# Number-dependent loads as gathers from GpSimd, masked products transposed by VectorE, factors B laid out by sample

## The chip, the cores and the metric

The kernel runs on one core of a Trainium2 chip. The metric is the device time of one execution in microseconds (us). A profile of one further execution of the same program stands beside it; its times count from the first instruction (the span). Engines: TensorE (PE, with its weight loads as PEld), VectorE (DVE), ScalarE (ACT), GpSimd (POOL), SyncE (SP), and 16 DMA engines that all queues share.

## The reference

`x` is (128, 32, 512): 128 samples of 32 rows of 512 floats. Two integer vectors of length 128 choose per sample an adapter (of 16) and a mixing matrix (of 16).

```python
# _L0_cond_ref, with R = 16 adapters of RANK = 16, F = 1376, H = 512, SCALE = 0.5
def lora_add(base, inp, A, B):
    Ab = A[layer_idx][lora_indices]          # one adapter per sample
    Bb = B[layer_idx][lora_indices]
    t = jnp.einsum('bri,bni->bnr', Ab, inp)
    return base + jnp.einsum('bor,bnr->bno', Bb, t) * SCALE
gate = lora_add(jnp.einsum('bnh,fh->bnf', x, W_gate), x, A_gate, B_gate)
up = lora_add(jnp.einsum('bnh,fh->bnf', x, W_up), x, A_up, B_up)
act = jax.nn.silu(gate) * up
down = lora_add(jnp.einsum('bnf,hf->bnh', act, W_down), act, A_down, B_down)
# and around it
x = x + down
x = x + jnp.einsum('bct,bcd->bdt', x, weights[condition])   # 32x32 matrix per sample
```

## The kernel before, in words

The rows are cut into 32 tiles of 128 rows, four samples (`SAMPLES`) of 32 rows each. The large weights are loaded once and stay in SBUF. Every fp32 operand of a matmul is split into a rounded part `hi` (ScalarE copies it to fp32r) and the rest `lo` (VectorE subtracts), and a product is three matmuls: hi x hi, hi x lo, lo x hi.

The adapter factors A (16 columns per sample, 64 for the four samples) are put beside the weights, so that the dense matmuls compute T = x A of all four adapters for all 128 rows. `t_mask` (VectorE, L693) multiplies T by the mask `own`, which keeps for each row the 16 columns of its own sample and scales by 0.5, and writes it twice side by side (`twice`), since the factor B has a hi and a lo part in the contraction: 2 x 64 = 128 columns. `t_transpose` (TensorE, L831) turns this with two transposes, one for gate and one for up, into the PSUM bank `t_bank`; `t_t` splits the result into `tt_hi` and `tt_lo`; `adapt(tile, j, g)` (L864) adds T^T against `b_gu`. For the down-projection the same is done with `td_mask`, `td_transpose` (L915), `td_t` and `adapt_down` (L921). In `b_gu` and `b_dn` half of the 128 partitions holds the hi part of the four samples' B and the other half the lo part; which half depends on the tile's parity (`b_half`). `b_raw` holds the raw B of two tiles, 64 partitions each, with gate, up and down in one row of 2F + H = 3,264 floats.

SP issues every DMA in an order written out by hand. The adapter numbers are in `idx`; SP reads each with `value_load` into a register and issues one DMA per sample: four for A (`load_a`), four for B (`load_b`, 16 partitions each), four for the 32x32 mixing blocks (`load_mix`). The activations are turned by VectorE in 32x32 blocks (`turn`, into `blocks`), written to DRAM by `put` and read back by `get` in the turned order (`at_raw`, in `stage`), and split by `act_t` on ScalarE and VectorE for the down matmuls (`down`). A batch b is 3 or 4 chunks of 128 columns; batch 2 of tile i-1 is used in the step of tile i.

TensorE's order in one step of the loop (`step`, L952): `dense(i,0,0)`, `dense(i,0,1)`, `down(i-1,1)`, `dense(i,1,0)`, `t_transpose(i)`, `down(i-1,2)` chunks 0 to 2, `adapt(i,0,0)`, the last chunk, `adapt(i,0,1)`, `adapt(i,1,0)`, `dense(i,1,1)`, `td_transpose(i-1)`, `adapt(i,1,1)`, `dense(i,2,0)`, `adapt_down(i-1)`, `dense(i,2,1)`, `adapt(i,2,0)`, `adapt(i,2,1)`, `down(i,0)`, `mix(i-1)`. VectorE's and ScalarE's orders are `step` at L769 and L575. In VectorE's, `mul(i,0)`, `turn(i,0)`, `b_slice(i+1,0)`, `a_down(i)`, `mul(i,1)`, `turn(i,1)`, `td_t(i-1)` come behind one another. The first tile (`first_step`) is interleaved with the split of the 35 pieces of weights, which pass through ten staging slots; `w_done` counts them.

Of the kernel before, what the change touches and what calls it, by code (L numbers as in the profile page):

```python
# [38 lines left out]
P = 128  # L39
# [29 lines left out]
def build(nc, x_rows, x_cols, w_gu, w_down, a_all, b_all, w_mix, indices, turned_out, out):  # L69
# [5 lines left out]
    RANK = b_all.shape[1]  # L75
# [13 lines left out]
    BD0 = 2 * F  # L89
    BROW = 2 * F + H  # L90
# [4 lines left out]
    with ExitStack() as ctx:  # L95
# [18 lines left out]
        b_raw = sb("b_raw", [P, BROW])  # L114
# [32 lines left out]
        t_bank = bank("t_bank")  # L147
        tt_ps = t_bank[:, 0:2 * P].rearrange("p (g n) -> p g n", g=2)
        tdt_ps = t_bank[:, 2 * P:3 * P]

        idx_ld = sem("idx_ld")
# [3 lines left out]
        b_ld = [sem(f"b_ld{n}") for n in range(2)]  # L155
# [5 lines left out]
        own_zero = sem("own_zero")  # L161
        own_set = sem("own_set")
        mix_zero = sem("mix_zero")
        w_hi_done = sem("w_hi_done")
# [27 lines left out]
        tt_mm = sem("tt_mm")  # L192
# [3 lines left out]
        tdt_mm = sem("tdt_mm")  # L196
# [23 lines left out]
        slots = [stage[:, n, :] for n in range(4)]  # L220
        at_raw = stage[:, 2:4, :].rearrange("p s (q c j) -> p s q c j", q=QUADS, j=Q)
# [4 lines left out]
        A_PIECES, ACT_PIECES = 18, 10  # L226
# [60 lines left out]
        def _(sp):  # L287
# [6 lines left out]

            def adapters(tile):
                return [sp.value_load(idx[0:1, bass.ds(tile.times(SAMPLES, s), 1)], min_val=0,
                                      max_val=a_all.shape[0] - 1) for s in range(SAMPLES)]

            def load_a(tile, which, first=False):
                if not first:  # L300
                    sp.wait_ge(ad_done, tile.times(1, -1))
                for s in range(SAMPLES):
                    sp.dma_start(a_raw[:, tile.parity, s, :],
                                 a_all[bass.ds(which[s], 1)].rearrange("a p n -> (a p) n")
                                 ).then_inc(a_ld[tile.parity], 16)

            def load_b(tile, which, first=False):
                if not first:
                    sp.wait_ge(bd_done, tile.times(1, -1))
                for s in range(SAMPLES):  # L310
# [5 lines left out]
            def load_mix(tile, first=False):  # L316
                which = [sp.value_load(idx[1:2, bass.ds(tile.times(SAMPLES, s), 1)], min_val=0,
                                       max_val=w_mix.shape[0] - 1) for s in range(SAMPLES)]
                if not first:
                    sp.wait_ge(mix_done, tile.times(1))  # L320
                for s in range(SAMPLES):
# [44 lines left out]
            for n in range(0, 2):  # L366
                load_piece(n)
# [3 lines left out]
            for n in range(2, 12):  # L371
                load_piece(n)
# [682 lines left out]
```

## Time and profile before

| what | value |
|---|---|
| time, median of 3 runs | 950.66 us (949.8 to 951.74) |
| the profiled execution | 951.87 us, span 950.0 us |
| TensorE busy | 930.3 us (98%) |
| VectorE busy | 512.2 us (54%) |
| ScalarE busy | 343.1 us (36%) |
| GpSimd busy | 0.8 us |
| moved by DMA | 125.24 MB, mean 132 GB/s |
| granted TensorE clock, mean | 0.992 |

Busy time counts an instruction from its start to its end, and matmuls overlap; so the distance between the starts of two matmuls, and not their length, says what one costs. Idle time of an engine matters only where another engine waits for it. The time between the span and the execution's own time, 1.87 us, lies around the program.

### The profile page before, as it was taken

Reading aid. Unit: us, or ns where it says so; the run is one execution under the profiler, and the core shown is the slowest. Engines: PE = TensorE matmul, PEld = TensorE weight load, DVE = VectorE, ACT = ScalarE, POOL = GpSimd, SP = SyncE. Lnnn points to the kernel's source line nnn. Section 1 sums busy time; section 2 is a strip of 40 time slices with the busy share of each in tenths; the row PEclk is TensorE's granted clock in tenths of the full one; section 3 lists DMA queues with packets and bytes.
Section 4 is the critical chain, followed back from the end, with each engine's and each line's share of the span. In section 5 each row is a group of like instructions: output and inputs, shape, how many; then the busy total and the mean of one; then the engine's idle time right before and its main releaser. Section 6 shows DMA issues by size and latency. Waiting matters only on the chain.

```text
span 950.0 us, 16509 instructions
## 1 busy us (share of the span) xinstructions
PE 930.3 (98%) x5190; PEld 840.4 (88%) x5190; DVE 512.2 (54%) x837; ACT 343.1 (36%) x581; POOL 0.8 (0%) x7
## 2 busy tenths in 40 slices
PE   7889999999999999999999999999999999999997
PEld 6769889999989999989999989999989999989997
DVE  3845565545655545655545655545655545655543
ACT  4742343333433333433333433333433333433321
POOL 0000000000000000000000000000000000000000
PEclk9799999999999999999999999999999999999999
DMA  8976455556545556545566545566545556545522
GB/s 212 255 141 148 111 134 122 131 133 144 131 121 124 128 135 147 123 125 123 128 133 147 127 121 127 125 135 143 128 123 125 126 134 149 126 119 127 116 63 66
DMA packets 125668, 125.24 MB, mean 132 GB/s; under 512 B 51442, under 2 KB 102132, under 8 KB 123604
## 3 DMA queue, kind: packets, MB, share of 16 engines
q1 hardware_dynamic: 125652, 125.04, 55.7%
q8 instruction: 8, 0.13, 0.1%
q14 instruction: 8, 0.07, 0.0%
HBM read 94.50 MB, written 30.47 MB: 132 GB/s over the span
## 4 chain that ended last, share of the span: by engine, by line
PE 90%; DMA 4%; SPq 3%; DVE 2%; issue 1%; ACT 0%; DVEq 0%; ACTq 0%
PE d_banks L908 28%; PE gu_ps L859 16%; PE gu_ps L856 16%; PE gu_ps L857 16%; PE gu_ps L871 4%; PE gu_ps L873 4%; DMA turned<-blocks 1%; DMA b_raw<-in_b_all 1%; DMA stage<-in_w_down 1%; PE d_banks L927 1%; PE d_banks L929 1%; PE mix_ps L940 1%; PE mix_ps L939 1%; PE mix_ps L941 1%; PE t_bank L836 1%
## 5 line engine op out<-in xcount | busy, mean ns | idle before, releaser
L856 PE MATMUL gu_ps<-wgu_hi,xt_hi 128*128 128x480 f32 x768 | 292.9, 381 | 1.8 <-DVE wgu_lo L622 1.1
L859 PE MATMUL gu_ps<-wgu_hi,xt_lo 128*128 128x480 f32 x768 | 292.7, 381 | 0.0
L857 PE MATMUL gu_ps<-wgu_lo,xt_hi 128*128 128x480 f32 x768 | 292.2, 380 | 0.0
L856 PEld LDWEIGHTS gu_ps<-wgu_hi,xt_hi 128*128 128x128 f32 x768 | 144.9, 189 | 24.8 <-DVE wgu_lo L622 2.2
L859 PEld LDWEIGHTS gu_ps<-wgu_hi,xt_lo 128*128 128x128 f32 x768 | 144.7, 188 | 22.8
L857 PEld LDWEIGHTS gu_ps<-wgu_lo,xt_hi 128*128 128x128 f32 x768 | 144.9, 189 | 22.4
L908 PE MATMUL d_banks<-wd_hi,at_hi 128*128 128x256 f32 (+2 forms) x704 | 155.0, 301 | 0.6 <-DVE wd_lo L622 0.6
L441 ACT ACTIVATE at_hi<-stage 128x512 fp32r<-128x512 f32 (+1 forms) x92 | 54.8, 596 | 274.1 <-DMA stage<-turned 274.1
L908 PE MATMUL d_banks<-wd_lo,at_hi 128*128 128x256 f32 (+2 forms) x704 | 152.4, 297 | 0.0
L908 PE MATMUL d_banks<-wd_hi,at_lo 128*128 128x256 f32 (+2 forms) x704 | 152.0, 297 | 0.0
L908 PEld LDWEIGHTS d_banks<-wd_hi,at_hi 128*128 128x128 f32 (+1 forms) x704 | 121.5, 190 | 5.2 <-DVE wd_lo L622 0.8
L622 DVE TENSOR_TENSOR b_gu<-b_raw,b_gu 64x960 fp32r<-64x960 f32 (+1 forms) x96 | 106.3, 1109 | 32.7 <-ACT b_gu L441 31.4
L908 PEld LDWEIGHTS d_banks<-wd_hi,at_lo 128*128 128x128 f32 (+1 forms) x704 | 119.4, 190 | 0.0
L908 PEld LDWEIGHTS d_banks<-wd_lo,at_hi 128*128 128x128 f32 (+1 forms) x704 | 119.3, 190 | 0.0
L497 ACT ACTIVATE act_sb<-gu_ps 128x480 f32<-128x480 f32 (+1 forms) x96 | 53.1, 554 | 156.7 <-PE gu_ps L873 156.7
L441 ACT ACTIVATE b_gu<-b_raw 64x960 fp32r<-64x960 f32 (+1 forms) x96 | 92.5, 965 | 13.0 <-PE gu_ps L873 6.7
L622 DVE TENSOR_TENSOR at_lo<-stage,at_hi 128x512 fp32r<-128x512 f32 (+1 forms) x92 | 59.2, 643 | 57.2 <-ACT at_hi L441 56.4
L662 DVE TENSOR_TENSOR act_sb<-gu_ps,act_sb 128x480 f32<-128x480 f32 (+1 forms) x96 | 60.8, 633 | 46.1 <-ACT act_sb L497 40.4
L871 PE MATMUL gu_ps<-b_gu,tt_hi 128*128 128x480 f32 (+1 forms) x192 | 74.5, 388 | 5.9 <-DVE tt_lo L622 5.3
L873 PE MATMUL gu_ps<-b_gu,tt_lo 128*128 128x480 f32 (+1 forms) x192 | 71.7, 374 | 0.0
L671 DVE STREAM_TRANSPOSE blocks<-act_sb 128x512 f32<-128x512 f32 (+1 forms) x92 | 61.3, 667 | 10.5 <-DMA turned<-blocks 1.1
L622 DVE TENSOR_TENSOR tt_lo<-t_bank,tt_hi 128x256 fp32r<-128x256 f32 x32 | 13.6, 424 | 98.6 <-ACT tt_hi L441 98.6
(65 smaller groups left out, 628.6 us busy)
## 6 DMA issues: line engine op xcount, KB each, us to landing
b_raw<-in_b_all SPq DMA_DIRECT2D x128, 204.0 KB, 5.8
a_raw<-in_a_all SPq DMA_DIRECT2D x128, 152.0 KB, 2.4
turned<-blocks SPq DMA_DIRECT2D x61, 256.0 KB, 2.4
stage<-turned SPq DMA_DIRECT2D x244, 64.0 KB, 1.9
xt_raw<-in_x_cols SPq DMA_DIRECT2D x32, 256.0 KB, 6.6
xr<-in_x_rows SPq DMA_DIRECT2D x32, 256.0 KB, 3.5
out<-xr SPq DMA_DIRECT2D x32, 256.0 KB, 6.8
turned<-blocks SPq DMA_DIRECT2D x31, 192.0 KB, 2.4
```

The lines of the kernel that those rows point to most:

```text
L441: return nc.scalar.activation(dst, src, ACT.Copy)
L497: nc.scalar.activation(act_sb[:, gu_cols(j)], gu_out(j, 0), ACT.Silu).then_inc(silu_done, 1)
L622: return nc.vector.tensor_tensor(dst, src, his.bitcast(F32), ALU.subtract)
L662: nc.vector.tensor_tensor(s, gu_out(j, 1), s, ALU.mult).then_inc(mul_done, 1)
L671: nc.vector.transpose(blocks[:, :, 0:n, :].rearrange("p k c j -> p c k j"), act_sb[:, P * k0:P * (k0 + n)].rearrange("p (c k j) -> p c k j ...
L836: last = nc.tensor.transpose(tt_ps[:, g, :], t_own[:, g].rearrange("p d n -> p (d n)"), ident[:])
L856: nc.tensor.matmul(ps, xt_hi[:, p, c, :], w_hi, start=(c == 0), stop=False)
L857: nc.tensor.matmul(ps, xt_hi[:, p, c, :], w_lo, start=False, stop=False)
L859: last = nc.tensor.matmul(ps, xt_lo[:, p, c, :], w_hi, start=False, stop=(j == 0 and c == HC - 1))
L871: nc.tensor.matmul(ps, tt_hi[:, g, :], b_gu[:, g, gu_cols(j)], start=False, stop=False, skip_group_check=(j == 0))
L873: nc.tensor.matmul(ps, tt_lo[:, g, :], b_gu[:, g, gu_cols(j)], start=False, stop=True, skip_group_check=(j == 0)).then_inc(up_mm if g else ...
L908: last = nc.tensor.matmul(d_banks[:, half, 0:cols.stop - cols.start], a[0:r, s, n, :], w[0:r, k, cols], start=(k == 0 and t == 0), stop=(k ...
```

## The change

It has three parts.

1. The loads that depend on the numbers leave SP. The host lays the numbers out per partition (`chosen`), a DMA brings them to `row`, and VectorE turns them into row numbers once (number x rows per matrix + own row). GpSimd then issues indirect DMAs (`gather`), whose row number comes from each partition's entry: four for A, one for B gate and up together (128 partitions, 2F floats each), one for B down (128 partitions, H floats), and one for the mixing blocks into `mix_in`, from which four GpSimd copies of 32x32 fill `mix_raw`. GpSimd's program is a list over all tiles with its own waits.
2. B is laid out by sample: partition = (sample, hi or lo, rank), so each sample's 32 partitions are its 16 ranks twice. Both halves are loaded from DRAM. ScalarE rounds all 128 partitions in place of 64; VectorE's `split_rows` computes `raw * of_lo - rounded` in one three-operand instruction, which leaves -hi in the first 16 rows of a sample and lo in the others; the mask `own` has -0.5 and 0.5 to match. `b_raw` now holds one tile's gate and up; `b_dn` has raw buffers of its own.
3. In this layout the masked product is nonzero only in the 32x32 blocks of a sample's rows against its own 32 columns, so a transpose of 32x32 blocks within their partitions is the whole transpose. VectorE does it (`t_turn`, `td_turn`) into SBUF (`tt_raw`), and TensorE's three transposes of a tile and the bank `t_bank` go. `blocks` moves into `stage`.

```diff
-            def load_b(tile, which, first=False):
-                if not first:
-                    sp.wait_ge(bd_done, tile.times(1, -1))
-                for s in range(SAMPLES):
-                    at = SR * tile.parity + RANK * s
-                    sp.dma_start(b_raw[at:at + RANK, :],
-                                 b_all[bass.ds(which[s], 1)].rearrange("a r n -> (a r) n")
-                                 ).then_inc(b_ld[tile.parity], 16)
...
             t0 = Tile(0, 0)
-            sp.dma_start(idx[:], indices).then_inc(idx_ld, 16)
+            sp.dma_start(row[:], chosen).then_inc(who_ld, 16)
             load_xt(t0, first=True)
-            for n in range(0, 2):
-                load_piece(n)
-            sp.wait_ge(idx_ld, 16)
-            of_t0 = adapters(t0)
-            load_a(t0, of_t0, first=True)
-            for n in range(2, 12):
-                load_piece(n)
-            load_b(t0, of_t0, first=True)
...
+            for n in range(0, GU_PIECES):
                 load_piece(n)
             load_xt(t0 + 1)
...
+            for n in range(GU_PIECES, len(pieces)):
                 load_piece(n)
             load_xt(t0 + 2)
...
         @block.gpsimd
         def _(pool):
+            def gather(to, rows, at, sem):
+                return nc.gpsimd.indirect_dma_start(to, None, rows, bass.IndirectOffsetOnAxis(at, 0)).then_inc(sem, 16)
+
+            def load_a(t):
+
+                if t >= 2:
+                    pool.wait_ge(ad_done, t - 1)
+                for s in range(SAMPLES):
+                    gather(a_raw[:, t % 2, s, :], a_all, row[:, t, s:s + 1], a_ld[t % 2])
+
+            def load_b(t):
+
+                if t >= 1:
+                    pool.wait_ge(b_done, NS * t)
+                gather(b_raw[:], b_all, row[:, t, SAMPLES:SAMPLES + 1], b_ld)
+
+            def load_b_down(t):
+                if t >= 2:
+                    pool.wait_ge(bd_done, t - 1)
+                gather(b_dn_raw[t % 2][:], bd_all, row[:, t, SAMPLES:SAMPLES + 1], bd_ld[t % 2])
+
+            def load_mix(t):
+                gather(mix_in[:], w_mix, row[:, t, SAMPLES + 1:], mix_ld)
+
+            def set_mix(t):
+                if t >= 1:
+                    pool.wait_ge(mix_done, t)
+                pool.wait_ge(mix_ld, 16 * (t + 1))
+                for s in range(SAMPLES):
+                    rs = slice(ROWS * s, ROWS * (s + 1))
+                    nc.gpsimd.tensor_copy(mix_raw[rs, rs], mix_in[rs, :]).then_inc(mix_set, 1)
+                pool.wait_ge(mix_set, SAMPLES * (t + 1))
...
+            pool.wait_ge(mix_zero, 1)
+            pool.wait_ge(row_done, 3)
+            load_a(0)
+            load_mix(0)
+            set_mix(0)
+            pool.wait_ge(w_done, B_PIECES)
+            load_b(0)
+            load_b_down(0)
+            pool.wait_ge(w_done, A_PIECES)
+            load_a(1)
+            load_b(1)
+            pool.wait_ge(w_done, len(pieces))
+            load_b_down(1)
+            load_a(2)
+            load_b(2)
+            load_b_down(2)
+            for t in range(1, TILES):
+                load_mix(t)
+                set_mix(t)
+                if t + 2 < TILES:
+                    load_a(t + 2)
+                    load_b(t + 2)
+                    load_b_down(t + 2)
...
+            def split_rows(dst, src):
+
+
+                return nc.vector.scalar_tensor_tensor(dst, src, of_lo[:, 0:1], dst.bitcast(F32), ALU.mult,
+                                                      ALU.subtract)
+
             def b_slice(tile, j):
-                half, other = b_half(tile)
                 dve.wait_ge(b_hi_done, tile.times(NS, j + 1))
-                lo(b_gu[other, :, gu_cols(j)],
-                   b_raw[half, 0:2 * F].rearrange("p (g f) -> p g f", g=2)[:, :, gu_cols(j)],
-                   b_gu[half, :, gu_cols(j)]).then_inc(b_done, 1)
+                split_rows(b_gu[:, :, gu_cols(j)], b_raw_cols(j)).then_inc(b_done, 1)
...
+            def t_turn(tile, first=False):
+
+
+                dve.wait_ge(t_done, tile.times(1, 1))
+                if not first:
+                    dve.wait_ge(tt_done, tile.times(1))
+                    dve.wait_ge(tdt_done, tile.times(1, -1))
+                nc.vector.transpose(tt_raw[:].rearrange("p g n -> p (g n)"),
+                                    t_own[:].rearrange("p g s d r -> p (g s d r)")).then_inc(tt_turned, 1)
...
+            def td_turn(tile, last=False):
+                dve.wait_ge(td_done, tile.times(1, 1))
+                dve.wait_ge(tt_done, tile.times(1, 1 if last else 2))
+                nc.vector.transpose(tdt_raw, flat(td_own)).then_inc(tdt_turned, 1)
...
                 mix(i - 1)
                 t_mask(i)
+                t_turn(i)
...
                 t_t(i)
-                td_mask(i - 1, first=second)
+                td_mask(i - 1)
+                td_turn(i - 1)
                 mul(i, 0)
...
                 dense(i, 1, 0, head=head)
-                t_transpose(i, first=head)
...
                 dense(i, 1, 1, head=head)
-                if prev:
-                    td_transpose(i - 1)
                 adapt(i, 1, 1)
```

SP's `step` loses `load_mix`, `adapters`, `load_a` and `load_b` and keeps the rest in its order. A staging area of the program for GpSimd's DMAs is 1024 in place of 512.

## Rows read from the trace of the kernel before

**Rows 1.** The page: busy time by engine, and the chain that ended last.

```profile
PE 930.3 (98%) x5190; PEld 840.4 (88%) x5190; DVE 512.2 (54%) x837; ACT 343.1 (36%) x581; POOL 0.8 (0%) x7
PE 90%; DMA 4%; SPq 3%; DVE 2%; issue 1%; ACT 0%; DVEq 0%; ACTq 0%
```

**Rows 2.** Windows, middle of the run: busy (instructions) by engine, clock, DMA share, GB/s.

```profile
465.00:520.00 55.00, 55.00 (x308) 49.70 (x306) 30.44 (x49) 19.81 (x33) 0.00 (x0) 1.00 0.56 127
```

**Rows 3.** TensorE's waits, whole span: us in total, times, longest.

```profile
PE gu_ps L871 <- DVE tt_lo L622: 5.3, 1, 5.3
PE t_bank L836 <- DVE t_own L699: 4.7, 1, 4.7
```

**Rows 4.** The chain that ended last, in order of time: start, us, what.

```profile
91.67 0.22 PE t_bank L836 x2
91.89 2.42 PE d_banks L908 x18
...
876.35 2.40 PE d_banks L908 x18
...
904.85 2.40 PE d_banks L908 x18
```

**Rows 5.** Timeline of one step, TensorE: start, us, instruction.

```profile
462.98 0.51 PE L908 MATMUL d_banks<-wd_hi,at_hi 128*128 128x256 f32 x2
...
473.01 0.19 PEld L927 LDWEIGHTS d_banks<-b_dn,tdt_hi 128*128 128x128 f32 x1
...
477.19 0.43 PE L908 MATMUL d_banks<-wd_hi,at_hi 128*128 128x256 f32 x2
```

**Rows 6.** The same timeline, ScalarE, VectorE and SP's queue.

```profile
468.13 0.89 ACT L441 ACTIVATE b_gu<-b_raw 64x832 fp32r<-64x832 f32 x1
...
470.10 0.89 DVE L622 TENSOR_TENSOR wd_lo<-a_raw,wd_hi 128x704 fp32r<-128x704 f32 x1
...
472.32 0.25 DVE L622 TENSOR_TENSOR tdt_lo<-t_bank,tdt_hi 128x128 fp32r<-128x128 f32 x1
...
474.93 0.56 DVE L622 TENSOR_TENSOR at_lo<-stage,at_hi 128x384 fp32r<-128x384 f32 x1 [0.26 <-ACT at_hi L441]
...
479.81 1.15 DVE L622 TENSOR_TENSOR b_gu<-b_raw,b_gu 64x960 fp32r<-64x960 f32 x1 [0.20 <-ACT b_gu L441]
...
485.18 1.85 SPq L312 DMA_DIRECT2D b_raw<-in_b_all  x4
...
486.59 0.63 ACT L441 ACTIVATE at_hi<-stage 128x512 fp32r<-128x512 f32 x1 [5.29 <-DMA stage<-turned]
```

**Rows 7.** The page's DMA issues: count, KB each, median us to landing.

```profile
a_raw<-in_a_all SPq DMA_DIRECT2D x128, 152.0 KB, 2.4
```

**Rows 8.** Groups by line and form, VectorE's transposes: busy us, mean ns, idle before.

```profile
L671 DVE STREAM_TRANSPOSE blocks<-act_sb 128x512 f32<-128x512 f32 x61 | 43.4, 711 | 8.1 <-DMA turned<-blocks 1.1
...
L671 DVE STREAM_TRANSPOSE blocks<-act_sb 128x384 f32<-128x384 f32 x31 | 17.9, 579 | 2.4
```

**Rows 9.** Windows, start-up and a stretch of the loop with B loads.

```profile
10.00:15.00 5.00, 4.30 (x21) 3.37 (x20) 3.73 (x7) 3.73 (x8) 0.00 (x0) 1.00 1.03 346
...
488.00:491.00 3.00, 3.00 (x18) 2.70 (x17) 0.54 (x1) 0.00 (x0) 0.00 (x0) 1.00 1.12 139
```

**Rows 10.** Timeline of the start-up, ScalarE, SP's queue and VectorE.

```profile
9.51 0.63 ACT L441 ACTIVATE wgu_hi<-a_raw 128x512 fp32r<-128x512 f32 x1 [3.66 <-DMA a_raw<-in_a_all]
...
23.88 0.90 ACT L441 ACTIVATE b_gu<-b_raw 64x832 fp32r<-64x832 f32 x1 [4.77 <-DMA b_raw<-in_b_all]
...
41.42 1.85 SPq L312 DMA_DIRECT2D b_raw<-in_b_all  x4
...
53.02 0.69 DVE L622 TENSOR_TENSOR wd_lo<-stage,wd_hi 128x512 fp32r<-128x512 f32 x1 [5.86 <-ACT wd_hi L441]
...
60.53 0.48 DVE L699 TENSOR_TENSOR t_own<-gu_ps,own 128x128 f32<-128x128 f32 x2
```

**Rows 11.** The chain that ended last, end of the start-up.

```profile
61.07 0.64 PE t_bank L836 x2
```

More of the change, by code:

```diff
@@ L154, in build @@
         a_ld = [sem(f"a_ld{n}") for n in range(2)]
-        b_ld = [sem(f"b_ld{n}") for n in range(2)]
+        b_ld = sem("b_ld")
+        bd_ld = [sem(f"bd_ld{n}") for n in range(2)]
         mix_ld = sem("mix_ld")
@@ L399, in step @@
                     load_xt(i + 2)
-                load_mix(i)
-                if more:
-                    which = adapters(i + 2)
                 put(i, 0)
@@ L406, in step @@
                 get(i, 1)
-                if more:
-                    load_a(i + 2, which)
                 load_x(i, first=head)
@@ L412, in step @@
                     get(i, 2)
-                if more:
-                    load_b(i + 2, which)
                 store(i - 1)
@@ L740, in first_step @@
                 t_mask(i, first=True)
+                t_turn(i, first=True)
                 b_slice(i, 0)
@@ L822, in _ @@
             act_t_bank(last, 2)
-            td_mask(last)
+            td_mask(last, last=True)
+            td_turn(last, last=True)
             td_t(last)
@@ L830, in _ @@
         def _(pe):
-            def t_transpose(tile, first=False):
-                pe.wait_ge(t_done, tile.times(1, 1))
-                if not first:
-                    pe.wait_ge(tt_done, tile.times(1))
-                for g in range(2):
-                    last = nc.tensor.transpose(tt_ps[:, g, :], t_own[:, g].rearrange("p d n -> p (d n)"),
-                                               ident[:])
-                last.then_inc(tt_mm, 1)
             def dense(tile, j, g, head=False):
@@ L913, in down @@
                         last.then_inc(dn_mm, 1)
-            def td_transpose(tile):
-                pe.wait_ge(td_done, tile.times(1, 1))
-                nc.tensor.transpose(tdt_ps, td_own[:].rearrange("p d n -> p (d n)"), ident[:]
-                                    ).then_inc(tdt_mm, 1)
             def adapt_down(tile):
@@ L943, in last_mix @@
             def last_mix(tile):
[L946 removed]
+                pe.wait_ge(mix_set, tile.times(SAMPLES, SAMPLES))
                 pe.wait_ge(h_done, tile.times(1, 1))
@@ L1033 @@
                            axis=2)
-    b_all = np.concatenate([b.transpose(0, 2, 1) for b in (bg, bu, bd)], axis=2)
+    n_tile = P // x.shape[1]
+    b_all = np.concatenate([b.transpose(0, 2, 1) for b in (bg, bu)], axis=2)
+    by_tile = [given[n].reshape(tiles, n_tile) for n in ("itok_B_2_6", "itok_B_0_15")]
+    chosen = np.concatenate([np.broadcast_to(by_tile[0], (P, tiles, n_tile))]
+                            + [np.repeat(b.T, x.shape[1], axis=0)[:, :, None] for b in by_tile], axis=2)
     arrays = {
```

163 lines of the change are left out of this document (74 added, 89 removed).

## The prediction

> **What bounds the kernel now.** I read the page first, then the chain that ended last, then the windows, the list of waits, and last the timeline of one step of the loop with the start-up. The page gives TensorE 98% of the span and puts 90% of the last chain on it, while VectorE is 54% busy and ScalarE 36% [rows 1]. In the middle of the run TensorE is busy for all of 55 us at the full granted clock, 1.00, with the DMA engines at 0.56 [rows 2]. So in the steady state nothing is waited for, and the time of a tile is the sum of TensorE's own issue steps. Matmul rows overlap, so a step is read from start to start. The same point of the program comes at 876.35 and 904.85: a tile costs 28.50 us [rows 4]. There are 32 tiles. The rest is the start-up, where two waits stand out: 5.3 us for `tt_lo` and 4.7 us for `t_own` [rows 3]. The reader should see two separate accounts: a steady one, where only work taken off TensorE counts, and a start-up one, where data arrives late.
>
> **Account 1: the PE transposes go.** Per tile three disappear. The pair for T holds the chain from 91.67 to 91.89, 0.22 us [rows 4]. The third, of td, is one of the same shape (128x128 against the same identity), so half of that, 0.11. Sum 0.33 us a tile, times 32 = 10.6 us. No other matmul changes shape: the four blocks of factors still fill 128 rows, only in another order.
>
> What replaces them lies on VectorE. A 32x32-block transpose of 512 columns is 711 ns and of 384 columns 579 ns [rows 8], so 1.03 ns a column: about 450 ns for 256 columns and 320 ns for 128, 0.8 us a tile on an engine that idles 46% of the time. What counts is the one tight spot. TensorE loads for `adapt_down` at 473.01 [rows 5]; `tdt_lo`, which it waits for, starts at 472.32 and ends at 472.57 [rows 6]: 0.44 us of slack. TensorE will reach that spot 0.33 earlier, measured from the start of the step. The work ahead of `tdt_lo` starts from a TensorE event (the end of `adapt(i,1,0)`, which starts the second silu), and that comes 0.22 earlier too, so 0.33 us of slack is left. `td_turn` isn't in it: it comes before `mul(i,0)`, far ahead, and costs at most 0.1 there. In it are `b_slice` as a three-operand instruction and `tdt_lo` from SBUF. No row has the three-operand form; its bounds are the two-operand row `b_gu`, 1.15 us at 960 columns [rows 6], and that plus one fixed part of such an instruction, some 0.18 us, which I get by taking 512 columns at 1.03 ns from 711 ns [rows 8]. Either end fits in 0.33, so I take 0. The other consumer on this path, `down(i,0)` at 477.19, needs `at_lo`, which ends at 474.93 + 0.56 = 475.49 [rows 5, 6]: 1.70 of slack, 1.37 after. `t_turn` sits behind `t_mask` and ahead of `act_t(i-1,2)`, where VectorE waits for data anyway.
>
> **Account 2: the loads move to GpSimd.** SP loses 8 value loads and 12 DMA issues a tile (4 A, 4 B, 4 mix); POOL gets 7 gathers, 4 small copies and their waits. No row shows a gather's issue. The lower bound is an SP issue, 1.85 us for four = 0.46 each [rows 6]; the upper is where POOL would set the pace, 28 us over 7 gathers and 4 copies, about 2.5 each. I take 1.2, between, nearer the SP row. Times in the loop, counted from D = 462.98, where `down(i-1,2)` begins [rows 5], and the next one 28.50 on:
> - A for tile t+2 is released by `ad_done`, at 470.10 + 0.89, D+8.0, and is needed behind the `at_hi` of 486.59, D+24 [rows 6]. Even at 2.5 each it has landed by D+8.0 + 10 + 2.4 = D+20.4, with the 2.4 us that an A load takes to land [rows 7].
> - B for t+2 is released by the last `b_slice` of t+1, which ends at 479.81 + 1.15 = 480.96, D+18.0. It is needed where ScalarE takes it at 468.13, one period later, D+33.7 [rows 6]: 15.7 us. It now has 128 rows of 11,008 bytes, 1.41 MB, and `b_dn` 0.26 MB: 1.67 MB for the 0.84 MB of before. The rate for it is bounded by 139 GB/s, in the window where the old B loads run at a DMA share above 1, and 346 GB/s, where weights on 128 partitions load [rows 9]: 12.0 or 4.8 us. I take 250, 6.7 us. By all three it lands in time, at D+18.0 + 1.2 + 12.0 = D+31.2 at worst. Cover in the steady state is whole, so I price it at 0.
> - mix: 4 KB x 4, released at the top of a step and wanted a step later: 0.
>
> What B can disturb is the round trip of `act_t(i-1,2)`. `get(i,2)` was ahead of B in SP's queue; now B is released 2 us before it and shares the engines. Its data is taken by ScalarE at 486.59, `at_lo` is done 1.35 later (487.94), and `down(i-1,2)` begins one period after 462.98, at 491.48 [rows 5, 6]: 3.5 us of slack. If the get has to let all 1.67 MB by at 250 GB/s it is some 3 us late: just hidden.
>
> The old loads put 16 rows of 13 KB each on 16 partitions, and run at 139 GB/s with full engines [rows 9]. 
> **The start-up.** (a) First A: before, it was taken at 9.51 [rows 10]. Now the row numbers are ready at about 3.7 (a 98 KB load, then five small VectorE instructions), four gathers at 1.2 end at 8.5, and with 2 us more, about A's landing [rows 7], it is 10.5: 1.0 late. The weights are no longer held behind SP's value loads. ScalarE splits eight pieces by then + 0.6 + 6 x 0.6, so `w_done` is 8 at about 15.0, and B0 is released there. Issue 1.2, landing 1.5, 1.41 MB at 250 GB/s 5.6: 23.3, where before it was 23.88 [rows 10]. So the 5.3 us wait stays, shortened by 0.5. (b) The second stall, 4.7 us, ends with `t_own` at 60.53 behind a row of VectorE work that began when the last `w_down` pieces came, at 53.02. They were queued behind the 0.84 MB of B for tile 1, issued at 41.42 [rows 10]. Now B1 goes by another queue, beside them. From about 40 on there are 1.41 MB of B1, some 1.2 MB of w_down and 0.26 of x: 2.9 MB at 250 = 11.5 us, so all is in by 51.5 and the pieces, sharing, by 50 or so. That is 3.5 us less stall, and TensorE no longer waits for `t_own` but two VectorE instructions later for `at_lo`, with `t_turn` (0.45) put in: 3.0 net. (c) TensorE loses its clock after these stalls; the second `L836` pair holds the chain 0.64 us instead of 0.22 [rows 11]. A shorter stall may save that, up to 2 us; I take 1.5. Sum 0.5 + 3.0 + 1.5 = 5.0, with ends at -4 (A0 late by 2.5 us a gather, B at 139) and +9 (no second stall, clock kept).
>
> **Sum.** The profiled execution took 951.87 (span 950.0 and 1.87 around it), 1.2 above the median of 950.66. 951.87 - 10.6 - 5.0 = 936.3; against the median 935.1. I predict 936.
>
> **Rivals.**
> 1. *Start-up gains nothing or loses.* For it: the first A waits for numbers, POOL, and four gathers; B0 waits for eight split weights. Against: weights come sooner. Start-up 0 to +4: 951.87 - 10.6 + 0..4 - 1.2 = 940 to 944.
> 2. *VectorE becomes late for `adapt_down`.* 0.33 us of slack, and the three-operand form is unpriced. Each 0.1 us beyond costs 3.2 us. Overrun 0.15 to 0.35: 935 + 4.8..11.2 = 940 to 946; at 0.33 all of the steady gain is gone, about 946.
> 3. *GpSimd blocks VectorE* (slower). A's four gathers start exactly at `ad_done`, just ahead of `tdt_lo`, which from now on reads two SBUF operands (before one was PSUM). Were one held for a gather's 1.2 us, TensorE would wait 1.2 - 0.33 = 0.9 us a tile: 936 + 28 = 964. It decides from (10.6 + 5.0)/31 = 0.5 us a tile on. Against: POOL has 0.8 us of work in the whole trace [rows 1], so nothing here shows it. The Trainium skill says in "SBUF — State Buffer", who interferes with whom, that a VectorE instruction with two SBUF inputs contends with a GpSimd instruction that reads SBUF and that the loser blocks fully, but also infers that descriptor generation needs only the write side. No row here can show either.
> 4. *B delays `get(i,2)` past its 3.5 us* (slower). At 139 GB/s 1.67 MB take 12 us, the get is 5 to 8 late, and TensorE waits 1.5 to 4.5 a tile: 980 to 1070. Against: 250 GB/s hides it, and sharing is better than waiting for all.
> 5. *The gathers take no effect on time at all and only the transposes count*: that is 940, in rival 1.
>
> **Chances.** Forecast (931 to 940) 0.55; rival 1 0.17; rival 2 0.12; rival 3 0.08; rival 4 0.05; no net change by a mix of these 0.03. Faster by over 0.2% (1.9 us, what a measurement can tell from nothing) 0.82, same 0.04, slower 0.14. Range 929 to 950: it takes in the start-up's good end and rivals 1 and 2, and leaves out 3 and 4 with 0.13 and a little below. The likeliest case's own range is 931 to 940.
>
> **What would show it.** Right: no L836 or L918, a period of 28.17 us, TensorE without idle between 100 and 900, `tt_lo`'s wait about 5 us, the `t_own` stall gone or under 2 us, B landing within 8 us. Wrong: a wait of `d_banks` L927 for `tdt_lo` in every tile (rivals 2, 3; in 3 a gather on POOL lies over it), a wait of L908 for `at_lo` (rival 4), a first dense matmul after 13 us or B0 after 27 (rival 1).

## The result, and the profile after

| | before | after |
|---|---|---|
| median of the runs timed together | 950.59 us (948.89 to 952.67, 10 runs) | 946.35 us (941.32 to 948.95, 10 runs) |
| ratio, 95% interval | | 0.9949 (0.9929 to 0.9970) |
| profiled execution | 951.87, span 950.0 | 941.32, span 939.5 |

The change makes the kernel faster by 0.5%, 4.2 us. The prediction was 936, so its effect was taken three and a half times too large (14.7 us under 950.66, for 4.2); the range 929 to 950 holds 946.35. The profiled execution of after is the fastest of its ten, so its start-up is read below beside a second profile of the same kernel (e0, 945.37), which is nearer the median.

The page of after: busy time by engine, the DMA queues (packets, MB, share of 16 engines' span), and the chain that ended last.

```profile
PE 920.0 (98%) x5094; PEld 833.4 (89%) x5094; DVE 526.2 (56%) x911; ACT 329.9 (35%) x581; POOL 264.5 (28%) x360
...
q1 hardware_dynamic: 97120, 77.93, 26.1%
q0 software_dynamic: 14336, 73.94, 24.0%
...
PE 94%; DMA 2%; DVE 1%; POOL 1%; issue 1%; ACT 0%; DVEq 0%; POOLq 0%
```

TensorE has 96 instructions fewer than in [rows 1], three a tile, and 10.3 us less busy time. The same stretch as [rows 2], and TensorE's waits as in [rows 3]:

```profile
465.00:520.00 55.00, 55.00 (x309) 50.04 (x308) 30.86 (x53) 18.20 (x34) 15.70 (x22) 1.00 0.52 165
```

```profile
PE gu_ps L907 <- DVE tt_lo L627: 6.9, 2, 4.1
PE gu_ps L892 <- issue: 4.5, 1, 4.5
...
PE d_banks L944 <- DVE at_lo L627: 1.3, 1, 1.3
```

In the loop nothing is waited for. The wait for `t_own` is gone. There are now two waits for `tt_lo` where one was (4.1 and 2.8), and a new one of 4.5 before the first dense matmul, which comes at 15.35 where it was 10.97. The chain of after, against [rows 4]:

```profile
107.27 2.40 PE d_banks L944 x18
...
135.42 2.40 PE d_banks L944 x18
...
923.71 2.40 PE d_banks L944 x18
```

From 107.27 to 135.42 is 28.15 us, a tile; before it was 28.50. The group at 135.42 stands at 135.35 in the trace of before. I call it the marker. 28 tiles later the last such group begins at 923.71, 788.29 us on; before it is 933.35, 798.00 on. So the profiled run gained 9.7 us behind the marker, 0.9 in the tail (from the start of the last group to the end of the span: 16.65 before, 15.79 after), and nothing ahead of it: there the transposes' gain of four tiles (1.3) and 5 us of start-up had been forecast. In e0 the marker is at 139.46 and the rest again 788.30; so near the median the start-up is 4 us longer again.

The start-up, first GpSimd, then ScalarE, against [rows 10]:

```profile
4.32 1.14 POOL L383 DMA_INDIRECT a_raw<-in_a_all,row  x1 [2.59 <-DVE row L855]
...
8.63 0.95 POOL L383 DMA_INDIRECT a_raw<-in_a_all,row  x1 [0.30 <-issue]
...
19.06 1.21 POOL L383 DMA_INDIRECT b_raw<-in_b_all,row  x1 [3.23 <-DVE wgu_lo L627]
```

```profile
13.89 0.63 ACT L449 ACTIVATE wgu_hi<-a_raw 128x512 fp32r<-128x512 f32 x1 [7.01 <-DMA a_raw<-in_a_all,row]
...
27.85 0.90 ACT L449 ACTIVATE b_gu<-b_raw 128x832 fp32r<-128x832 f32 x1 [8.71 <-DMA b_raw<-in_b_all,row]
...
65.49 0.63 ACT L449 ACTIVATE wgu_hi<-a_raw 128x512 fp32r<-128x512 f32 x1 [6.55 <-DMA a_raw<-in_a_all,row]
```

The first A is taken 4.4 us later than before, B0 4.0 later. And there is a wait that the prediction had no step for. The chain there:

```profile
53.96 0.64 ACT wd_hi L449
54.62 0.70 DVE wd_lo L627
...
55.84 1.48 POOL stage L383
...
57.62 1.95 POOL a_raw L383
...
62.61 2.86 DMA a_raw<-in_a_all,row
65.49 0.64 ACT wgu_hi L449
...
67.24 0.46 PE gu_ps L907
```

GpSimd's list has `wait_ge(w_done, len(pieces))` and `load_b_down(1)` ahead of `load_a(2)`. So A of tile 2 goes out only when the last weight is split, at 57.62 to 63.56, and ScalarE, whose list has `a_gu(2)` ahead of `t_t(1)`, makes TensorE wait 2.8 us for `tt_lo` of tile 1.

The second stall of before, for `t_own`, needs a closer look. First the trace of before: TensorE's last transposes ahead of the stall, the last weight split, and the first `down` matmul behind it; then the trace of after, where the last split is the line at 54.62 above.

```profile
53.16 0.60 PE L883 MATMUL tr_ps<-ident,act_sb 128*128 128x128 f32 x4
...
54.98 0.68 DVE L622 TENSOR_TENSOR wd_lo<-xr,wd_hi 96x512 fp32r<-96x512 f32 x1
...
61.73 0.85 PE L908 MATMUL d_banks<-wd_hi,at_hi 128*128 128x256 f32 x2
```

```profile
57.28 0.60 PE L919 MATMUL tr_ps<-ident,act_sb 128*128 128x128 f32 x4
...
61.80 0.53 PE L944 MATMUL d_banks<-wd_hi,at_hi 128*128 128x256 f32 x2 [1.30 <-DVE at_lo L627]
```

The wait fell from 4.7 to 1.3, but TensorE goes on at 61.80 as it did at 61.73: the data came no earlier, and TensorE came 4.1 us later.

The granted clock is the other loss. The first 100 us before, after, in e0 and in e9 (below), with the clock third from the right:

```profile
0.00:100.00 100.00, 85.57 (x442) 74.98 (x443) 57.78 (x100) 47.91 (x84) 0.85 (x7) 0.93 0.75 182
```

```profile
0.00:100.00 100.00, 84.55 (x428) 74.85 (x429) 58.55 (x113) 45.41 (x83) 36.31 (x47) 0.91 0.64 214
```

```profile
0.00:100.00 100.00, 80.91 (x407) 71.39 (x408) 56.25 (x108) 42.74 (x78) 35.42 (x47) 0.88 0.65 214
```

```profile
0.00:100.00 100.00, 86.02 (x459) 76.92 (x460) 63.67 (x121) 47.50 (x86) 44.00 (x51) 0.95 0.68 224
```

A mean that is lower by 0.01 over 100 us costs at most one us, and less where TensorE is idle anyway. So up to 3 of the 4 us between the markers of e0 and of the fastest execution can be clock, and up to 5 us of what e0 loses in its start-up against before.

### The profile page after: what moved, and what is told of

Its sections match the earlier page's. It is cut to its first block, busy times and chain, and to the rows that moved or that the text cites. A ratio compares the mean times of both kernels' runs of the same rounds, so it can differ in the third digit from the quotient of the medians.

```text
span 939.5 us, 14743 instructions
## 1 busy us (share of the span) xinstructions
PE 920.0 (98%) x5094; PEld 833.4 (89%) x5094; DVE 526.2 (56%) x911; ACT 329.9 (35%) x581; POOL 264.5 (28%) x360
## 4 chain that ended last, share of the span: by engine, by line
PE 94%; DMA 2%; DVE 1%; POOL 1%; issue 1%; ACT 0%; DVEq 0%; POOLq 0%
PE d_banks L944 29%; PE gu_ps L895 17%; PE gu_ps L893 17%; PE gu_ps L892 17%; PE gu_ps L907 4%; PE gu_ps L909 4%; DMA b_raw<-in_b_all,row 1%; DMA a_raw<-in_a_all,row 1%; PE d_banks L957 1%; PE d_banks L959 1%; POOL a_raw L383 1%; PE mix_ps L970 1%; PE mix_ps L969 1%; PE mix_ps L971 1%; DVE wgu_lo L627 1%
## 5 line engine op out<-in xcount | busy, mean ns | idle before, releaser
L383 POOL DMA_INDIRECT a_raw<-in_a_all,row x128 | 139.2, 1087 | 237.9 <-DVE wd_lo L627 190.8
L944 PE MATMUL d_banks<-wd_hi,at_hi 128*128 128x256 f32 (+2 forms) x704 | 151.7, 296 | 1.9 <-DVE at_lo L627 1.3
L724 DVE TENSOR_TENSOR t_own<-d_banks,own 128x128 f32<-128x128 f32 x32 | 9.3, 291 | 210.3 <-PE d_banks L944 210.3
L650 DVE SCALAR_TENSOR_TENSOR b_gu<-b_raw,of_lo,b_gu 128x960 fp32r<-128x960 f32 (+1 forms) x96 | 112.2, 1171 | 25.2 <-ACT b_gu L449 25.1
L449 ACT ACTIVATE b_gu<-b_raw 128x960 fp32r<-128x960 f32 (+1 forms) x96 | 92.2, 963 | 34.0 <-PE gu_ps L909 25.2
L383 POOL DMA_INDIRECT b_raw<-in_b_all,row x32 | 31.1, 973 | 194.2 <-DVE b_gu L650 190.7
L907 PE MATMUL gu_ps<-b_gu,tt_hi 128*128 128x480 f32 (+1 forms) x192 | 72.6, 378 | 7.4 <-DVE tt_lo L627 6.9
```

Source lines behind the costliest of these rows:

```text
L383: return nc.gpsimd.indirect_dma_start(to, None, rows, bass.IndirectOffsetOnAxis(at, 0)).then_inc(sem, 16)
L449: return nc.scalar.activation(dst, src, ACT.Copy)
L650: return nc.vector.scalar_tensor_tensor(dst, src, of_lo[:, 0:1], dst.bitcast(F32), ALU.mult, ALU.subtract)
L907: nc.tensor.matmul(ps, tt_hi[:, g, :], b_gu[:, g, gu_cols(j)], start=False, stop=False, skip_group_check=(j == 0))
L944: last = nc.tensor.matmul(d_banks[:, half, 0:cols.stop - cols.start], a[0:r, s, n, :], w[0:r, k, cols], start=(k == 0 and t == 0), stop=(k ...
```

## The experiments

The edits are shown abridged: only their main lines, with some arguments and semaphores left out. All times are medians; each batch has its own runs of the kernel before, whose medians were 949.78 to 950.62. "Marker" is the group named above, in the profiled execution. From it to the last such group all kernels with the change's loop need the same 788.3 us (e6 and e4 have other loops), so it tells what the start-up cost in that one execution. Where two kernels' intervals overlap, as for e7, e9 and e10, the order of their medians is not certain.

| kernel | us (range, runs) | ratio to before (95%) | marker |
|---|---|---|---|
| e0 the changed kernel again | 945.22 (944.19 to 949.30, 10) | 0.9952 (0.9936 to 0.9967) | 139.46 |
| e6 PE transposes back | 956.13 (953.49 to 958.67, 8) | 1.0056 (1.0039 to 1.0072) | 142.98 |
| e4 no gathers | 981.75 (978.69 to 983.68, 5) | 1.0334 (1.0315 to 1.0353) | |
| e1 A2 early | 943.44 (938.92 to 947.38, 6) | 0.9922 (0.9894 to 0.9950) | 138.81 |
| e3 e1, A0 by SP | 945.11 (942.62 to 947.84, 6) | 0.9933 (0.9916 to 0.9951) | 141.88 |
| e5 weights behind A0 | 945.46 (942.77 to 947.95, 7) | 0.9949 (0.9932 to 0.9966) | 136.87 |
| e7 e1, B0 first | 937.02 (935.85 to 939.26, 5) | 0.9857 (0.9835 to 0.9880) | 132.60 |
| e8 e1, B3 held | 943.75 (942.22 to 944.89, 6) | 0.9925 (0.9906 to 0.9943) | 139.00 |
| e9 e7, B3 held | 935.23 (934.84 to 936.54, 5) | 0.9840 (0.9826 to 0.9853) | 129.03 |
| e10 e9, weights before A1 | 934.66 (934.18 to 937.95, 5) | 0.9839 (0.9823 to 0.9855) | 128.27 |
| e12 e7, A0 by SP | 940.69 (940.14 to 941.16, 4) | 0.9895 (0.9880 to 0.9910) | 134.25 |
| e11 e10, A0 by SP | 936.14 (934.98 to 937.24, 5) | 0.9842 (0.9828 to 0.9855) | 131.15 |
| e13 e7, three-operand splits | 937.26 (934.79 to 938.35, 4) | 0.9871 (0.9856 to 0.9886) | 128.90 |
| e14 e10, the same | 935.09 (934.29 to 939.44, 5) | 0.9855 (0.9834 to 0.9876) | 128.78 |

**e0, the changed kernel unchanged.**

> The changed kernel unchanged, to see an execution near its median (946.4 us), since the profiled one (941.3) was the fastest of ten. Theory start-up: the executions differ in when the first A and B arrive and in how long TensorE runs at half clock, so a slower execution shows the same tile period of 28.15 us and a later end of the start-up. Theory loop: a slower execution shows TensorE waits inside the loop (for at_lo, tdt_lo or tt_lo), some tiles above 28.15 us. Time 942 to 949 by both.

It gives 945.22. The loop is the same and the start-up ends later, as the first theory has it. `at_lo` is waited for twice, 2.6 us before 61.50 and 1.3 us before 97.03. The second time looks like this on GpSimd and ScalarE:

```profile
86.78 0.97 POOL L383 DMA_INDIRECT b_raw<-in_b_all,row  x1 [6.66 <-DVE b_gu L650]
...
95.62 0.63 ACT L449 ACTIVATE at_hi<-stage 128x512 fp32r<-128x512 f32 x1 [9.37 <-DMA stage<-turned]
```

SP issued that get at 87.17, just behind the gather of 1.41 MB, and it came at 95.6; the fastest execution issued it at 84.69, ahead of the gather at 85.84, and had it at 88.1. That is rival 4's mechanism, once, at the gather of tile 3's B.

**e6, the three PE transposes put back**, all else as changed.

```
+ for g in range(2): last = nc.tensor.transpose(tt_ps[:, g, :], flat(t_own[:, g]), ident[:])
+ nc.tensor.transpose(tdt_ps, flat(td_own), ident[:]).then_inc(tdt_turned, 1)
- nc.vector.transpose(tt_raw..., t_own...) ; nc.vector.transpose(tdt_raw, flat(td_own))
```

> The changed kernel with the three TensorE transposes of before put back (T and td turned into PSUM) and VectorE's two in-place transposes out; gathers and layout stay. Theory (account 1: the steady gain is these three transposes alone): the loop period goes from 28.15 back to 28.48 us, and the time from about 946 to 956 (ratio to before 1.006), as the start-up's loss of 5 to 6 us stays. Rival (the loop gained because SP's queue was relieved, or the transposes were hidden in part): the period stays near 28.15 to 28.3 and the time near 946 to 950.

The chain of e6, the marker and its last like:

```profile
142.98 2.40 PE d_banks L940 x18
...
940.24 2.40 PE d_banks L940 x18
```

797.26 over 28 tiles is 28.47, against 28.15: 0.32 us a tile, 10.3 in all. The time rises by 9.8 (from 946.35) to 10.9 (from 945.22). Account 1 stands, and without the move of the transposes the rest of the change costs 5.8 us against its own runs of before (950.29).

**e4, SP does all loads** (value loads, one DMA a sample), with the new layout and VectorE's transposes.

```
- gather(b_raw[:], b_all, row[:, t, SAMPLES:SAMPLES + 1], b_ld)
+ for s in range(SAMPLES): sp.dma_start(b_raw[ROWS*s:ROWS*(s+1), :], b_all[bass.ds(which[s], 1)]...)
```

> The layout of B by sample, its doubled bytes and VectorE's transposes, but every number-dependent load issued by SP with value loads as before (12 plus 4 DMAs a tile for B down, B onto 32 partitions per DMA); no gathers and no GpSimd copies. Theory start-up: period 28.15 us as in the changed kernel, the start-up like that of the kernel before or up to 4 us longer for the larger B: 940 to 945. Theory loop (gathers disturb the loop): executions spread as little as those of the kernel before, and the median is 4 to 6 us under the changed kernel's. If SP becomes late for its put and get, TensorE waits for at_lo and it is above 950.

The time is above 950, as the expectation has it for an SP that is late, but the wait is for `tdt_lo` and not for `at_lo`: TensorE waits for it 28 times, 29.2 us in all. Its waits, and one tile on SP and VectorE:

```profile
PE d_banks L955 <- DVE tdt_lo L636: 29.2, 28, 2.2
```

```profile
479.83 1.85 SPq L336 DMA_DIRECT2D mix_raw<-in_w_mix  x4
484.51 0.55 SPq L358 DMA_DIRECT2D turned<-stage  x1
...
486.91 0.71 DVE L687 STREAM_TRANSPOSE stage<-act_sb 128x512 f32<-128x512 f32 x1 [2.05 <-DMA turned<-stage]
487.55 0.25 DVE L636 TENSOR_TENSOR tdt_lo<-tt_raw,tdt_hi 128x128 fp32r<-128x128 f32 x1
```

SP's list (16 DMAs and 8 value loads a tile for adapters and mix) makes the put go out at 484.51; VectorE can't refill `blocks` before it has landed, and `tdt_lo` stands behind. So the gathers are no mere exchange: they are what lets the new layout in, since SP's queue has no room for it.

**e1, A of tile 2 ahead of the wait for all weights.**

```
  load_b(1)
+ load_a(2)
  pool.wait_ge(w_done, len(pieces))
  load_b_down(1)
- load_a(2)
```

> The changed kernel with the four gathers of tile 2's A issued ahead of GpSimd's wait for the last weight piece. Theory start-up: the 2.8 us wait for tt_lo in the second tile goes, 2 to 4 us less than the changed kernel (the half clock after it included). Theory loop: the loop sets the loss, and this changes nothing (within 1 us).

The 2.8 us wait at 67 is gone. The time falls by 1.8 against e0 and 2.9 against the first measurement; the intervals overlap, so only the trace is sure, and in it TensorE waits for `at_lo` 5.0 us in all, where the changed kernel's two profiles have 1.3 and 3.9.

**e3, e1 with the first A by SP** (value loads, as before the change).

> As the kernel with tile 2's A early, and in addition the first tile's A is loaded by SP with value loads ahead of the weights, as before the change. Theory start-up: A is split at 9.5 us instead of 13.9, the first dense matmul comes 4 us earlier, and with tile 2's A the kernel is 5 to 8 us below the changed one: 939 to 941. Theory loop: at most 1 to 2 us of this shows in the median.

A0 is taken at 9.23, as before the change, but B0 still at 28.03 and the time is no better. An early A is worth nothing while B0 stays late. The edit itself kept B0 late: SP loads the row numbers behind A0, so B0's gather, behind the mixing copies, was as late as ever (19.05).

**e5, weight pieces 2 and on held until A0 has landed.**

```
+ sp.wait_ge(a_ld[0], 16 * SAMPLES)
```

> The changed kernel, with the third and all later weight pieces held back on SP until the first A has landed. Theory (A0's slow landing, 5.24 us for the fourth gather, is the weights' traffic; but A0 is not what the start-up waits for in the end, B0 is): A0 is taken at about 11 to 11.5 instead of 13.89, the eighth split weight is no earlier than 17, so B0 is not taken earlier than 27 and the time stays within 1 to 2 us of the changed kernel's (945.2 and 946.35), more likely above it. Rival (a gather of A lands slowly by itself): A0 still at 13 to 14, and all weights later by as much, 948 to 951.

A0 is taken at 11.22 instead of 13.89, 1.9 us after the fourth gather's end in place of 4.3: 2.4 us of A's lateness are the weights' traffic. B0's gather goes out at 20.04 and the time stays, as the theory said.

**e7, e1 with B0 directly behind A0.**

```
  load_a(0)
+ load_b(0)
+ load_b_down(0)
  load_mix(0)
  set_mix(0)
- pool.wait_ge(w_done, B_PIECES)
- load_b(0)
- load_b_down(0)
```

> As e1 (A of tile 2 queued ahead of the wait for all weights), and on GpSimd B of tile 0 directly behind A of tile 0: not behind the mixing matrices' gather and copies, and not behind the eighth split weight. Theory (tt_lo's wait of 4 to 6 us is set by B0's release): B0's gather goes out near 10 instead of 19, B0 is taken before 20, the tt_lo wait falls under 1.5 us, and the time is 2 to 4 us under e1's 943.4: 939.5 to 941.5. Rival (the start-up is bound by bytes: weights, A and B share 350 GB/s, and B ahead only delays the weights by its 1.67 MB, 4.8 us): the wait moves to TensorE's waits for weights, TensorE is busy as late as before, 943 to 946.

937.02, 6.4 under e1: the largest step of all, and the two intervals do not overlap. It is more than its expectation (2 to 4). The trace of e7, GpSimd, ScalarE and TensorE:

```profile
9.58 0.95 POOL L383 DMA_INDIRECT b_raw<-in_b_all,row  x1 [0.30 <-issue]
...
18.84 0.89 ACT L448 ACTIVATE b_gu<-b_raw 128x832 fp32r<-128x832 f32 x1
...
43.25 0.63 ACT L448 ACTIVATE wgu_hi<-a_raw 128x512 fp32r<-128x512 f32 x1 [4.77 <-DMA a_raw<-in_a_all,row]
...
45.26 0.78 PE L943 MATMUL d_banks<-wd_hi,at_hi 128*128 128x256 f32 x2 [4.74 <-DVE wd_lo L626]
```

B0 is taken at 18.84 instead of 27.85, and no wait for `tt_lo` is left, though the first dense matmul comes no sooner (15.15). Besides the 5.8 us before it two waits remain: 4.7 for `wd_lo`, above, and 2.7 for `at_lo` near 88, the collision of e0. Both were tried. A part of the 6.4 us, up to 4, can be clock: the mean over the first 100 us is 0.95 in e7 and 0.91 in e1. The edit takes B0 from behind two things at once, the eighth split weight and the mixing copies; which of them held it more was not tried apart.

**e8 and e9, B of tile 3 held until the get is back**, on e1 and on e7.

```
  load_a(t + 2)
+ if t == 1: pool.wait_ge(at_hi_done, 6)
  load_b(t + 2)
```

> As e1, and the B gather of tile 3 held back on GpSimd until the last blocks of tile 1 have come back (the get that lost to it). Theory (in tile 3's place, near 96 us, the wait for at_lo of 1.8 to 2.9 us is the get queued behind the 1.41 MB of B: rival 4's mechanism, once): that wait is gone and the time is 1.5 to 2.5 us under e1's 943.4, 941 to 942. Rival (the get is late whatever B does, or B is then late itself): a wait of 1.5 us or more near 96 to 110 stays, for at_lo or for b_slice, and the time is 943 to 945.

> The kernel of e7 (937.02) with the B gather of tile 3 held back until the last blocks of tile 1 are back, the edit of e8. In e7's trace TensorE waits 2.7 us for at_lo at 86 to 88.7 and its clock falls behind it. Theory (the get loses to B's gather once, and that stall costs time now that the start-up before it is short): the wait is gone, 933.5 to 935. Rival (as e8 against e1: the wait is gone, yet the time is not, as a stall at one place only moves): 936.5 to 937.5.

In both traces the late wait is gone. On e7 the median falls by 1.8 us, to 935.23, just above the 933.5 to 935 expected; the intervals overlap, so the trace is surer than this number. On e1 the time stays (943.75 against 943.44): the wait for `at_lo` at 61 to 66 us, ahead of the edit, is 5.2 in e8's profile where it is 2.9 in e1's, so the rival's number came without its reason. With executions this far apart ahead of the edit, e8 by itself settles nothing.

**e10, e9 with the rest of `w_down` split before `a_gu(1)`**, on ScalarE and VectorE.

```
- a_gu(i + 1)
  for n in range(GU_PIECES + 4, len(pieces)):
      weights(n)
+ a_gu(i + 1)
```

> The kernel of e9, and on ScalarE and VectorE A of tile 1 is taken behind the last seven weight pieces of w_down, not ahead of them. In e7's trace A of tile 1 came at 43.25, after gathers of 2.15 to 3.24 us each, and the pieces that stood behind it left TensorE waiting 4.7 us for wd_lo. Theory (the order in ScalarE's queue makes that wait, not the bytes): the wait falls under 1.5 us and the time is 2 to 3.5 us under e9's, near 931. Rival (the w_down pieces are late by themselves, as weights, A and B share some 300 GB/s): the wait stays over 3 us, the time within 1 us of e9's.

The 4.5 us wait for `wd_lo` is gone, but the time falls only 0.6, within the noise. Where the time went, on ScalarE, VectorE and TensorE:

```profile
45.16 0.63 ACT L450 ACTIVATE wd_hi<-xr 96x512 fp32r<-96x512 f32 x1 [1.73 <-DMA xr<-in_w_down]
...
46.43 0.68 DVE L628 TENSOR_TENSOR wgu_lo<-a_raw,wgu_hi 128x512 fp32r<-128x512 f32 x1
...
47.22 0.74 PE L893 MATMUL gu_ps<-wgu_hi,xt_hi 128*128 128x480 f32 x1 [4.10 <-issue]
```

TensorE gets through tile 0 and then stands 4.1 us before tile 1's first dense matmul, which needs A of tile 1; and that is now behind the last weight piece, which landed at 45.1. The order did make the wait for `wd_lo`, as the theory said, and the new order made another of nearly the same length. 934.66 is the lowest median of all kernels.

**e12 and e11, A0 by SP and B0 as GpSimd's first gather**, on e7 and on e10.

> The kernel of e7, and A of tile 0 comes by SP with value loads behind the first weight piece, as before the change, while GpSimd starts with the gather of B of tile 0 near 4.3 us. Theory (with B0 early the first A decides: in e7 TensorE is idle from 9.3 to 15.15): the first dense matmul comes near 12 to 12.5 and the time is 2 to 3 us under e7's 937.02. Rival (bytes decide: A, B and weights share 350 GB/s, and whichever comes first, the rest is late by as much): TensorE waits for weights or tt_lo in turn, 936 to 938.

> The edits of e9, e10 and e12 together. If each gains what its theory says and the gains add, 928 to 930; if the bytes of the start-up bound it, not under e10's or e12's better by more than 1 us.

Neither gains: e12 is at 940.69 against 937.02, 2.7 above its rival's upper end, and e11 at 936.14 against 934.66, within the noise. In e12 B0's 1.67 MB now goes out at 4.8, just ahead of A0 (5.15) and of all weight pieces but one. With the DMA engines full A0's loads take 7.0 us to land, and ScalarE takes A0 only at 14.95, behind the second weight piece, which SP issued at 7.09 and which came at 14.49. A0 first, then B0, with the weights beside them, is the better order for e7's kernel.

**e13 and e14, the weight splits as three-operand instructions**, on e7 and e10. The four gathers of A1 took 2.15, 2.62, 3.24 and 1.46 us in e7.

```
- lo(pieces[n][1], slot(n), pieces[n][0])
+ nc.vector.scalar_tensor_tensor(pieces[n][1], slot(n), 1.0, pieces[n][0], mult, subtract)
```

> The kernel of e7 with the 35 weight splits on VectorE as three-operand instructions (times 1.0, minus the high part) in place of two-operand subtractions: same values, same inputs, some 0.06 us longer each. Theory (VectorE's two-operand form with both inputs in SBUF holds GpSimd's gather, the three-operand form does not): the four gathers of tile 1's A take 0.95 to 1.3 us each in place of 2.15, 2.62, 3.24 and 1.46, A is taken by ScalarE 3 to 5 us earlier than e7's 43.25, TensorE's wait of 4.7 us for wd_lo falls under 2, and the time is 1.5 to 3.5 us under e7's 937.02. Rival 1 (any busy VectorE instruction on SBUF holds it): the gathers still take 2 to 3 us, 937 to 938. Rival 2 (the DMA engines' load slows the gather's issue): the same.

> The kernel of e10 (934.66) with the same edit. There A of tile 1 is taken behind the weights, so the gathers' length should matter less: by the theory of e13 B of tile 1, taken at 49.82 after a wait, comes 3 to 4 us earlier, and the time is 1 to 3 us under e10's, 932 to 933.5; by the rivals it stays at 934.5 to 935.5.

GpSimd in e13, the same four gathers:

```profile
30.65 2.15 POOL L383 DMA_INDIRECT a_raw<-in_a_all,row  x1 [9.31 <-DVE wgu_lo L630]
33.10 2.62 POOL L383 DMA_INDIRECT a_raw<-in_a_all,row  x1 [0.30 <-issue]
36.03 3.23 POOL L383 DMA_INDIRECT a_raw<-in_a_all,row  x1 [0.30 <-issue]
39.57 1.46 POOL L383 DMA_INDIRECT a_raw<-in_a_all,row  x1 [0.30 <-issue]
```

My theory fell: the form changes nothing. What is left is a coincidence that repeats to 0.01 us. VectorE in e13:

```profile
33.69 1.22 DVE L630 SCALAR_TENSOR_TENSOR wgu_lo<-xr,wgu_hi 128x480 fp32r<-128x480 f32 x2
34.82 1.22 DVE L650 SCALAR_TENSOR_TENSOR b_gu<-b_raw,of_lo,b_gu 128x960 fp32r<-128x960 f32 x1
35.95 2.50 DVE L630 SCALAR_TENSOR_TENSOR wd_lo<-stage,wd_hi 128x512 fp32r<-128x512 f32 x4
38.36 0.69 DVE L626 TENSOR_TENSOR at_lo<-tr_ps,at_hi 128x512 fp32r<-128x512 f32 x1
```

The second gather ends at 35.72, 0.90 after 34.82; the third at 39.26, 0.90 after 38.36. It looks as if a gather's 0.9 us began when VectorE left its row of weight splits. But in e1 a gather at 45.08 took 0.94 with such splits around it. Whether VectorE holds GpSimd there, and under what condition, stays open.

## Why the prediction was right or wrong

- **Account 1, right.** Forecast 0.33 us a tile and 10.6; the period fell by 0.35, and e6 gives 0.32 and 9.8 to 10.9. VectorE's part fitted in the slack: `t_turn` 0.45, `td_turn` 0.31 as estimated; the three-operand `b_slice` 1.21 against 1.15. Rival 2 did not come: no wait for `tdt_lo`.
- **Account 2 in the loop, right.** A gather of A is 1.09 us on average with 0.30 between two, so 1.4 from start to start (forecast 1.2, bounds 0.46 and 2.5), and TensorE has 800.00 us busy of the 800 from 100 to 900. Rival 3 did not come. The 0.56 of the DMA engines [rows 2] fell to 0.52 though 127 GB/s became 165. By the Trainium skill, page "SBUF — State Buffer", section on the DMA port swizzle, a transfer over all 128 partitions reaches more ports than one over 16. This agrees with the fall, but no run isolates the ports from the other differences between the loads.
- **Rival 4** was taken as a matter of the steady slack. In the loop it stays hidden; at tile 3's B, where the get still runs late, TensorE waits 1.3 us in e0 and 2.7 in e7 for it, and e9's median, with that B held, is 1.8 lower.
- **Start-up (a), wrong: this is the step that failed.** "10.5: 1.0 late" was 13.89. Of the 3.4 us, 1.1 are the gathers, which ended at 9.58 and not at 8.5, and 2.3 the landing: 4.3 us where the prediction had 2, from the loop's 2.4 [rows 7]. The DMA engines were full of weights (e5: 11.22 without them). Then "`w_done` is 8 at about 15.0, and B0 is released there" was 19.06: ScalarE's list puts six of the eight pieces behind A0, so A0's delay passed on whole, and grew by 0.7. B0's landing itself, 7.1 forecast from the end of the issue, was 7.6. "23.3" became 27.85, and everything behind it in the lists shifted by 4 us. Releasing B0 at 9.58, earlier still than the 15.0 of the prediction, is worth 6.4 us (e7).
- **Start-up (b), wrong too, though its sign was met.** The sign to look for, "the `t_own` stall gone or under 2 us", came by luck: 4.7 became 1.3 for `at_lo` (2.6 in e0) since TensorE arrived 4.1 us later, not since the data came 3.0 earlier. By step (b) the last `w_down` pieces were to be in by 50 or so. They no longer stood behind B1, and the last landed 4.4 us after its issue, where before it took 8.8. But they wait for staging slots, which (a)'s delay freed later: SP issued the last at 49.51, where it was 45.39. So the last split ended at 55.31 against 55.66 before, and nothing was gained.
- **Start-up (c), met in one execution only.** From 60 to 65 us the granted clock was 1.00 in the profiled run, where the trace of before has 0.66. In e0, nearer the median, it was 0.78 there, 0.50 from 65 to 70 (all at the lower of its two levels, 1.2 and 2.4 GHz) and 0.70 from 70 to 75, after TensorE had stood 2.6 us, and then 1.8. Yet in the profiled run it stood 1.3 and then 2.8 us and kept 1.00; what decides the fall, these traces do not show. Ahead of that, the idle time that (a) caused cost clock that the prediction did not price: from 15 to 20 us it was 0.50, where it was 1.00.
- **A step was missing:** what stands behind GpSimd's waiting instruction. `load_a(2)` stood behind the wait for the last weight, as on SP before. But SP issued it at 56.23 to 58.13, and ScalarE took it at 60.86; the four gathers lie behind one of `b_dn` and go out from 57.62 to 63.56, taken at 65.49. That made TensorE wait 2.8 us; in e1 the wait is gone.
- **The sum.** Steady 10.6 forecast, about 10.3 to 11.1 measured. Start-up -5.0 forecast; against the median, with 4.2 gained in all, it is +6 to +7. That is rival 1, "start-up 0 to +4", whose upper end was too low by 2 to 3 us. With B0's, A2's and B3's place mended (e9) it does run at 935, but that is another kernel than the one forecast, and its agreement with the 936 is luck. The steps e1, e7 and e9 together take 10.0 us off e0.

## What to carry to other kernels

Price a load that moves to another queue at the traffic of its new moment, not at its median landing: counted from the issue, the gathers of A take 3.5 us to land at the median, and the fourth of A0, beside the weights, took 5.2. When loads get a queue of their own, write that queue's list beside the consumers' lists. Look for each load that stands behind a wait it doesn't need (here B0 and A2), and for each that can now run ahead of a more urgent one (B3); these three places were worth 10 us, as much as the whole steady gain. A wait that has become shorter proves no gain: compare the time at which the engine goes on, which here was 61.73 and 61.80. A steady gain can be proved apart from the start-up by a marker in the chain: behind it all variants with the same loop took the same 788.3 us.

## What the runs showed of the hardware

- The DMA engines' busy share fell as bytes rose: before 125.04 MB on SP's queue took 55.7% of the engines, after both queues' 151.87 MB take 50.1%.
- A gather's issue holds GpSimd 0.94 to 0.95 us at least, and the next starts 0.30 later, whether it moves 152 KB or 1.41 MB.
- The first three gathers of A1 stretch to 2.15, 2.62 and 3.23 us when issued in the start-up's row of weight splits, the same to 0.01 us in e7, e9, e10, e13 and e14. In e11 and e12 they take 2.34, 2.64 and 3.23 to 3.24.
- Executions of one kernel differ by 5 to 8 us (941.32 to 948.95, e0 944.19 to 949.30, e1 938.92 to 947.38). In the two that were profiled, the fastest and e0, the loop takes the same 788.3 us and the start-up differs by 4.0. e9's five lie within 1.7, e10's five within 3.8.
- The mean granted clock of the first 100 us is 0.93 before, 0.91 and 0.88 in the two profiles of the changed kernel, and 0.95 in e7, e9 and e10.
